# The B product of every fourth state group made on TensorE in the last batch of a selective-scan kernel

### What does this kernel compute?

```python
xn = layernorm(x)
u, gate = split(xn @ W_in.T)
u = silu(conv(u) + conv_b)                      # 4 taps over the steps
dt, B, C = split(u @ Wx.T)                      # 32, 16, 16; each is then RMS-normalised
delta = softplus(dt @ Wdt.T + dt_bias)
# for each step t, channel d and state n:
state[d, n] = exp(delta[d] * A[d, n]) * state[d, n] + (delta[d] * u[d]) * B[n]
y[d] = sum over n of state[d, n] * C[n]
s = ((y + u * D_param) * silu(gate)) @ W_out.T
out = x + s * silu(xn @ expert_w[e].T + expert_b[e])     # e: the expert of the token
```

### What was edited?

In batch 3 (CROSSED_BATCHES) the B product of each unit's fourth chunk (CROSSED) is made on TensorE. It needs w = delta times u with the steps on the partitions: TensorE transposes it for each pair of units (WT) and ScalarE copies it out (WA). It also needs, for each of the four states and two blocks of 128 steps, a diagonal matrix of B: TensorE transposes the normalised projections once (BT), ScalarE copies the four columns out (BC) and scales the identity by them (BD) into the quarter of the B buffer that these chunks no longer read. A product is then two jobs of two matmuls of 512 columns (PB), and ScalarE copies each job's bank into the state buffer (PA). The chunks that GpSimd makes go from 24 to 22: units 14, 27 and 29 leave, unit 28 joins. The experts' bias has one buffer where it had two, with a semaphore of its own; its load for the next tile is issued once the add of the tile before is done. Many steps of the table move by one to a few, and the order of the kinds of tasks in a step (FIRST) changes.

The diff, with most rows of the step table left out:

```diff
...
 
 R_STATE, R_U, R_DELTA, R_YD = 6, 12, 4, 16
 POOLED = 1
+CROSSED, CROSSED_BATCHES = CH - 1, (3,)
 PRODUCT_AHEAD = 3
 
 
...
 SUM = 2
 
 
-POOLED_UNITS = (1, 3, 4, 5, 6, 8, 10, 11, 12, 13, 14, 16, 17, 18, 19, 21, 22, 23, 24, 26, 27, 29, 30, 31)
-B_LOAD_AT = ((26, 28, 29, 29), (29, 30, 27, 29), (30, 31, 27, 31))
+POOLED_UNITS = (1, 3, 4, 5, 6, 8, 10, 11, 12, 13, 16, 17, 18, 19, 21, 22, 23, 24, 26, 28, 30, 31)
+B_LOAD_AT = ((26, 28, 31, 31), (29, 30, 27, 29), (28, 31, 30, 29))
 AT = {
-    "U": (3, 5, 9, 20, 32, 35, 38, 51, 64, 79, 81, 82),
-    "UA": (5, 7, 10, 22, 34, 37, 40, 53, 66, 80, 83, 84),
-    "UC": (5, 7, 11, 22, 34, 37, 40, 53, 66, 80, 83, 84),
+    "U": (3, 5, 9, 20, 32, 35, 38, 51, 64, 80, 81, 82),
+    "UA": (5, 7, 10, 22, 34, 37, 40, 53, 66, 81, 83, 84),
+    "UC": (5, 7, 11, 22, 34, 37, 40, 53, 66, 81, 83, 84),
     "SU": (23, 23, 23, 23, 53, 53, 53, 53, 85, 85, 85, 85),
     "X": (23, 53, 86),
     "XS": (24, 54, 87),
...
-    "D": (2, 7, 15, 25, 30, 40, 49, 56, 63, 72, 80, 88, 91, 103, 110),
-    "DX": (3, 7, 17, 25, 31, 41, 49, 58, 64, 73, 80, 90, 95, 105, 110),
-    "DW": (5, 12, 18, 27, 35, 43, 52, 59, 66, 75, 82, 92, 99, 107, 114),
+    "D": (2, 7, 15, 24, 30, 40, 49, 56, 63, 70, 80, 88, 91, 103, 109),
+    "DX": (3, 7, 17, 25, 31, 41, 49, 58, 65, 73, 80, 91, 95, 105, 112),
+    "DW": (3, 12, 18, 27, 35, 43, 53, 59, 66, 75, 84, 92, 99, 107, 115),
-    "Y": (6, 10, 14, 18, 22, 26, 30, 34, 38, 41, 46, 50, 54, 58, 62, 66, 69, 74, 78, 83, 85, 90, 94, 98, 103, 106, 109, 114, 117, 121, 125, 128),
-    "B": (11, 20, 26, 35, 43, 52, 57, 68, 76, 83, 91, 101, 109, 116, 123),
+    "Y": (6, 10, 13, 18, 22, 26, 30, 34, 38, 41, 46, 50, 55, 57, 62, 66, 69, 74, 78, 83, 85, 90, 94, 98, 103, 106, 109, 114, 117, 121, 125, 128),
+    "B": (11, 20, 26, 35, 42, 53, 59, 68, 76, 83, 91, 101, 109, 116, 123),
-    "E": (13, 14, 18, 22, 24, 27, 30, 31, 33, 40, 43, 44, 47, 52, 56),
-    "EV": (14, 16, 20, 22, 26, 28, 31, 32, 34, 40, 44, 47, 48, 53, 57),
+    "E": (14, 15, 18, 22, 24, 27, 30, 32, 33, 40, 43, 44, 47, 52, 56),
+    "EV": (15, 16, 20, 22, 26, 28, 31, 32, 34, 40, 44, 47, 48, 53, 57),
-    "OM": (64, 68, 76, 77, 87, 89, 100, 100, 109, 115, 121, 123),
+    "OM": (64, 68, 76, 77, 87, 89, 95, 99, 108, 115, 120, 122),
+    "BT": (89,),
+    "BC": (90,),
+    "BD": (95,),
+    "WT": (94, 102, 110, 117),
+    "WA": (95, 103, 111, 118),
+    "PB": (95, 97, 99, 100, 103, 104, 107, 108, 111, 112, 115, 116, 118, 120, 123, 124),
+    "PA": (96, 98, 99, 101, 105, 106, 108, 109, 113, 114, 116, 117, 119, 121, 124, 125),
...
         return [(kind, b, tt) for b in range(BATCHES) for tt in range(TB)]
     if kind in ("CH", "RT", "RO", "RP", "OR", "OF"):
         return [(kind,)]
+    if kind in ("BT", "BC", "BD"):
+        return [(kind, b) for b in CROSSED_BATCHES]
+    if kind in ("WT", "WA"):
+        return [(kind, BP * b + p) for b in CROSSED_BATCHES for p in range(BP)]
+    if kind in ("PB", "PA"):
+        return [(kind, JT * b + j, h) for b in CROSSED_BATCHES for j in range(JT) for h in range(2)]
     if kind == "OQ":
         return [(kind, 1), (kind, 0)]
     count = {"Y": UNITS, "B": PAIRS - 1, "BA": PAIRS - 1, "SG": BATCHES, "SF": BATCHES - 1, "SC": TT}.get(kind, 2)
...
 PLAN = [(q, TIMES[q]) for q in range(-1, LAST + 1)]
 ORDER = [t for _, ts in PLAN for t in ts]
 
-PE_KINDS = ("T", "U", "X", "XM", "D", "G", "RT", "XT", "E", "B", "O", "OP")
+PE_KINDS = ("T", "U", "X", "XM", "D", "G", "RT", "XT", "E", "B", "O", "BT", "WT", "PB", "OP")
 JOBS = [t for t in ORDER if t[0] in PE_KINDS]
 
 SPARE_BANKS = {("U", 2): "yp", ("U", 3): "wp", ("T", 2): "dA0 low", ("T", 3): "dA0 high", ("T", 5): "dA1 low"}
...
     return q % CH == POOLED and q // CH in POOLED_UNITS
 
 
+def crossed(q):
+
+    return q // (CH * JT) in CROSSED_BATCHES and q % CH == CROSSED
+
+
+def on_tensor(chunks):
+
+    return sum(map(crossed, range(chunks)))
+
+
 def b_loads(b, c):
 
     return 16 * (b if c == 0 else b + 1)
...
 
 def on_vector(chunks):
 
-    return chunks - on_gpsimd(chunks)
+    return chunks - on_gpsimd(chunks) - on_tensor(chunks)
 
 
 def on_gpsimd(chunks):
...
         ud = sb("ud", [P, 2, STEPS])
         wsb = sb("wsb", [P, 2 * STEPS])
         st = sb("st", [P, R_STATE, CW])
+        wt = sb("wt", [P, 2, TB, P])
+        bt = sb("bt", [P, TB, NC])
         bb = sb("bb", [P, STATES * STEPS])
+        diag = bb[:, CROSSED * CW:(CROSSED + 1) * CW].rearrange("p (t n c) -> p t n c", t=TB, n=NC)
         cb = sb("cb", [P, STATES * STEPS])
         gt = sb("gt", [P, 2, TB, CHAN])
         ygt = sb("ygt", [P, 2, TB, P])
         yd = sb("yd", [P, R_YD, STEPS])
         xg = sb("xg", [P, 2, HID])
         xgt = sb("xgt", [P, KT, P])
-        ebr = sb("ebr", [P, 2, HID])
+        ebr = sb("ebr", [P, HID])
         yr = sb("yr", [P, HID])
         fg = sb("fg", [P, TB, HID])
         xr = sb("xr", [P, TB, HID])
...
         l_c = [sem(f"l_c{c}") for c in range(CH)]
         l_xg = [sem(f"l_xg{s}") for s in range(2)]
         l_e = [sem(f"l_e{s}") for s in range(2)]
+        l_eb = sem("l_eb")
         l_xr = [sem(f"l_xr{t}") for t in range(TB)]
         l_fg = [sem(f"l_fg{t}") for t in range(TT)]
 
...
 
         filled = {n: sem(f"filled_{n}") for n in PE_KINDS + ("LG", "BL", "OR", "OQ", "OL")}
         freed = {n: sem(f"freed_{n}") for n in PE_KINDS[:-1] + ("LG", "BL")}
+        diag_done = sem("diag_done")
         cleared, zeroed, const_half = sem("cleared"), sem("zeroed"), sem("const_half")
         var_done, rstd_done, xn_done = sem("var_done"), sem("rstd_done"), sem("xn_done")
         ua_done, tap_done = sem("ua_done"), sem("tap_done")
...
                 sp.wait_ge(s_bc, 16 * (b + 1))
                 last = CH * JT * b - CH + c
                 if which == 0:
+                    if c == CROSSED and b in CROSSED_BATCHES:
+                        return
                     if b:
                         sp.wait_ge(wb_done, on_vector(last + 1))
                     if b and c == POOLED:
...
                     sp.wait_ge(freed["E"], k - 1)
                 e = sp.value_load(ek[0:1, k:k + 1], min_val=0, max_val=EXPERTS - 1)
                 sp.dma_start(ew[:, s, :, :], exp_w[bass.ds(e, 1), :, :, :].rearrange("o p k h -> (o p) k h")).then_inc(l_e[s], 16)
-                sp.dma_start(ebr[:, s, :], exp_b[bass.ds(e, 1), :].broadcast_to([P, HID])).then_inc(l_e[s], 16)
+
+            def load_expert_bias(k):
+                if k:
+                    sp.wait_ge(freed["E"], k)
+                e = sp.value_load(ek[0:1, k:k + 1], min_val=0, max_val=EXPERTS - 1)
+                sp.dma_start(ebr[:, :], exp_b[bass.ds(e, 1), :].broadcast_to([P, HID])).then_inc(l_eb, 16)
 
             def store_expert_tile(k):
                 sp.wait_ge(freed["E"], k + 1)
...
                         for k in range(2):
                             load_expert_tokens(k)
                             load_expert_weights(k)
+                            if k == 0:
+                                load_expert_bias(0)
                     if t[0] == "XA" and t[1] + 2 < ETILES:
                         load_expert_tokens(t[1] + 2)
                     if t[0] == "EV":
                         store_expert_tile(t[1])
+                        if t[1] + 1 < ETILES:
+                            load_expert_bias(t[1] + 1)
                         if t[1] + 2 < ETILES:
                             load_expert_weights(t[1] + 2)
                         if t[1] == ETILES - 1:
...
                         if p:
                             pool.wait_ge(wp_done, p)
                             pool.wait_ge(pb_done, on_gpsimd(2 * CH * p))
+                        if (p - 1) // BP in CROSSED_BATCHES and p > BP * CROSSED_BATCHES[0]:
+                            pool.wait_ge(filled["WT"], p - BP * CROSSED_BATCHES[0])
                         nc.gpsimd.tensor_tensor(wsb[:, :], pair(dl, p, R_DELTA), pair(ur, p, R_U), ALU.mult).then_inc(w_done, 1)
                     if t[0] == "SC":
 
...
 
                 softplus_out(1, spx_done, spe_done, spl_done)
 
+            def diagonals(b):
+
+                act.wait_ge(freed["BT"], CROSSED_BATCHES.index(b) + 1)
+                if b == CROSSED_BATCHES[0]:
+                    act.wait_ge(wb_done, on_vector(CH * JT * b))
+                else:
+                    act.wait_ge(filled["PB"], 2 * on_tensor(CH * JT * b))
+                for tt in range(TB):
+                    for n in range(NC):
+                        last = nc.scalar.activation(diag[:, tt, n, :], ident, ACT.Copy, scale=bt[:, tt, n:n + 1])
+                last.then_inc(diag_done, 1)
+
             def table(name):
 
                 nc.scalar.preload_act_table_set(name)
...
                         continue
                     if q >= 0 and t[0] in silus and (not at or tasks[at - 1][0] not in silus):
                         table("silu_and_others")
-                    job = {"TA": "T", "UA": "U", "XS": "X", "GA": "G", "XA": "XT", "BA": "B", "DX": "D"}.get(t[0])
```

(57 more changed lines are left out.)

### Where does the old version spend its time?

One profiled execution on the slowest core, in us unless ns is written; L12 is line 12 of the kernel. 1 busy time (PEld: TensorE's weight loads), 2 busy tenths in 40 slices (PEclk: granted clock), 3 DMA queues, 4 the chain that ended last, 5 costly groups with the idle time before them and its releaser, 6 DMA issues. The chain is left out here.

```text
span 533.2 us, 7038 instructions
## 1 busy us (share of the span) xinstructions
PE 441.3 (83%) x2192; PEld 322.3 (60%) x2192; DVE 495.0 (93%) x474; ACT 372.6 (70%) x806; POOL 423.3 (79%) x221
## 2 busy tenths in 40 slices
PE   6989998789889999988994868988778645776896
PEld 5858666556656667655653655866657534765664
DVE  3779879999989999899999999999999999999994
ACT  1463756767987856576898966769988756885550
POOL 1025648999966658899977999997889999999992
PEclk9985999999999999999997999999998886868998
DMA  8628502565427990437006710002003512000003
GB/s 275 257 86 323 206 0 100 210 236 167 168 101 297 309 361 31 139 138 252 26 2 247 246 41 0 21 20 80 1 22 98 219 35 85 20 1 0 21 1 98
DMA packets 21332, 65.85 MB, mean 124 GB/s; under 512 B 2768, under 2 KB 3024, under 8 KB 19120
## 3 DMA queue, kind: packets, MB, share of 16 engines
q1 hardware_dynamic: 18192, 56.50, 30.3%
q0 software_dynamic: 2256, 8.13, 4.2%
q10 hardware_dynamic: 848, 0.79, 0.5%
HBM read 53.22 MB, written 12.19 MB: 123 GB/s over the span
## 5 line engine op out<-in xcount | busy, mean ns | idle before, releaser
L519 POOL TENSOR_TENSOR st<-st,cb 128x1024 f32<-128x1024 f32 x127 | 298.0, 2365 | 41.0 <-DVE st L830 31.9
L830 DVE TENSOR_TENSOR_SCAN st<-dA,st 128x1024 f32<-128x1024 f32 x128 | 290.2, 2277 | 4.3 <-ACT dA L620 4.0
L620 ACT ACTIVATE dA<-dl,ch 128x255 f32<-128x255 f32 x512 | 212.6, 465 | 64.5 <-DVE st L830 64.0
L1048 PE MATMUL yp<-cst,st 128*128 128x128 f32 x1024 | 137.6, 288 | 22.6 <-POOL st L519 22.6
L1048 PEld LDWEIGHTS yp<-cst,st 128*128 128x128 f32 x1024 | 123.5, 150 | 36.4 <-POOL st L519 29.5
L819 DVE TENSOR_TENSOR st<-wp,bb 128x1024 f32<-128x1024 f32 x104 | 124.8, 1200 | 2.5 <-DMA bb<-bc_by_state 1.2
L1045 PE MATMUL mp<-wg,xnt 128*128 128x512 f32 x128 | 60.1, 615 | 4.8 <-DVE ur L864 2.3
L1045 PE MATMUL mp<-shared,yd 128*128 128x256 f32 (+1 forms) x224 | 61.7, 429 | 1.1 <-DVE gt L1029 0.8
L1045 PE MATMUL mp<-shared,xgt 128*128 128x512 f32 x120 | 54.5, 597 | 2.8 <-DVE yr L1021 2.3
L510 POOL TENSOR_TENSOR st<-wsb,bb 128x1024 f32<-128x1024 f32 x24 | 56.8, 2367 | 0.0
L1045 PE MATMUL mp<-xnt,wu 128*128 128x256 f32 x224 | 50.5, 380 | 1.6 <-DVE fg L1029 1.6
(11 more groups left out here) (124 smaller groups left out, 400.6 us busy)
## 6 DMA issues: line engine op xcount, KB each, us to landing
shared<-in_exp_w SPq DMA_DIRECT2D x15, 1024.0 KB, 5.2
cb<-bc_by_state SPq DMA_DIRECT2D x16, 512.0 KB, 6.6
bb<-bc_by_state SPq DMA_DIRECT2D x15, 512.0 KB, 4.8
tokens_by_expert<-xr POOLq DMA_DIRECT2D x1, 3840.0 KB, 12.9
xg<-tokens_by_expert SPq DMA_DIRECT2D x15, 256.0 KB, 5.8
ebr<-in_exp_b SPq DMA_DIRECT2D x15, 256.0 KB, 6.0
expert_rows<-yr SPq DMA_DIRECT2D x15, 256.0 KB, 2.0
shared<-in_x SPq DMA_DIRECT2D x8, 256.0 KB, 8.4
```

Source lines behind the costliest of these rows:

```text
L519: nc.gpsimd.tensor_tensor(st[:, q % R_STATE, :], st[:, q % R_STATE, :], cb[:, c * CW:(c + 1) * CW], ALU.mult).then_inc(cm_done, 1)
L620: last = nc.scalar.activation(dA[q % 2][:, n * STEPS + 1:(n + 1) * STEPS], dl[:, i % R_DELTA, 1:STEPS], ACT.Exp, scale=ch[:, j, at:at + 1])
L830: nc.vector.tensor_tensor_scan(st[:, q % R_STATE, :], dA[q % 2][:, :], st[:, q % R_STATE, :], 0.0, ALU.mult, ALU.add).then_inc(scan_done, 1)
L1048: return nc.tensor.matmul(o, src, ident, is_transpose=True, start=start, stop=stop, skip_group_check=True)
```

### How fast was the old version?

| | before |
|---|---|
| time, median of 3 | 536.88 us |
| time of the profiled execution | 534.96 us |
| its span | 533.2 us |
| VectorE (DVE) busy | 495.0 us, 93% |
| TensorE (PE) busy | 441.3 us, 83% |
| GpSimd (POOL) busy | 423.3 us, 79% |
| ScalarE (ACT) busy | 372.6 us, 70% |
| mean granted TensorE clock | 0.933 |

### What happened to the run time?

The kernel now needs 1.0% more time.

The changed kernel takes 542.5 us (median of 4 runs, 540.94 to 543.94), the kernel before beside it 536.56 us (4 runs, 536.1 to 539.79). The ratio is 1.0104 with a 95% interval of 1.0076 to 1.0133, so the change costs 1.04%, about 5.6 us. The profiled execution took 540.94 us, with a span of 539.1 us.

A forecast was written before the change was run, and what follows sets the result against it. With VectorE relieved, GpSimd was taken to limit the last stretch, TensorE and ScalarE having room on average. The terms -2.4 - 2 + 1.2 + 1 gave -2.2 us from 536.9; the prediction was 534.5 us, range 529 to 541.

The forecast's parts named there:

- Single bias buffer: Expert tiles in neighbouring steps: the load can start only when the add before has read the buffer, perhaps 1 us more.
- Unit 14 no longer pooled: Between 130 and 230 us VectorE, busy 95.3 of 100 us, takes the extra product, costing 1.2 us.
- The gain of the last batch: Last batch, GpSimd taking over as limit: it gives GpSimd's 2.4 us and perhaps 2 us of its idle time.
- VectorE's relief of 8.4: Last batch: VectorE loses eight B products and gets one back from GpSimd, 7 x 1.2 us = 8.4 us less.
- The rival that was named: Last batch: TensorE delays sums, ScalarE's evictions delay exponentials, about 1 us per eight units, 543 us; slower by over 1%: 0.14.
- TensorE's load: 405 to 525 us: 32 matmuls at 0.63 us and 16 transposes at 0.31 add some 25 us, about 113 of 120.

### Why was the prediction wrong?

The forecast was 534.5 us, a small gain (its own terms, -2.2 us from 536.9, give 534.7), with 541 us as the upper end; measured were 542.5 us, 1.04% slower. The main cause is not the diagonal product but what the change altered ahead of the last batch: the single buffer for the experts' bias, and a step table that was moved there too. With two bias buffers and the old steps put back together, and the last batch left as changed, the kernel took 536.38 us, the time of the kernel before (ratio 0.9996, interval 0.9975 to 1.0017). Put back alone, the two buffers took off 0.47% (540.28 us) and the old steps, with unit 14 made on GpSimd again, 0.67% (539.29 us): 2.5 and 3.6 us, each known to some 2 us by the intervals. Together they are the whole loss.

- **Single bias buffer: forecast +1 us, measured +2.1 and +2.5 us.** The mechanism was seen rightly, the load can start only behind the add that reads the buffer, but it was mis-sized. From the end of one add to the start of the next went 4.9 us (180.26 to 185.12 us in the trace after): 1.1 us until SyncE had issued the store of the rows and then the bias, and 3.75 us until the add could start. Between two adds in neighbouring steps VectorE has 3.3 us of other work. The changed table has three such pairs, and each waited, 1.0, 1.6 and 1.4 us. Two buffers put back in the changed kernel gave 2.5 us; one buffer alone in the kernel before, which has two such pairs, cost 2.1 us (538.94 us against 537.03, by the ratio 1.0039).
- **Moved steps: no term in the forecast, measured +3.6 us together with unit 14.** This is the step that failed most. The sum priced the work that was added and removed, and took the retimed table as free. Putting back 42 steps, two loads of B, the order of kinds and unit 14 gave 539.29 us. Parts of it show in the trace. Early on, a small copy of VectorE fell beside a product of GpSimd and took 2.31 us in place of 0.22, for a slip of 1.1 us against the kernel before; with two bias buffers and the new steps it is 1.2 us, and no kernel with the old steps has it. One add moved from step 14 to 15, next to that at 16, which makes the third wait for the bias, 1.0 us. And one task that gates a unit's finished sum (Y) moved from step 58 to 57, where VectorE stood 1.17 us for a sum of TensorE's that it had not waited for before. No single step was put back alone, so these are readings of traces.
- **Unit 14 no longer pooled: forecast +1.2 us, borne out by the trace.** With the buffers and the steps put back and only unit 14's product left on VectorE, the first 64 chunks took 259.7 us, against 258.4 with that product on GpSimd too. The time (536.69 us, ratio 0.9999 against 0.9996) is too coarse to confirm it. The forecast read the price from 130 to 230 us, but the product lies near 275; there too VectorE was nearly full (39.0 of 40 us from 250 to 290 in the kernel before).
- **The gain of the last batch: forecast 4.4 us, of VectorE's relief of 8.4; in the trace 3.0 between the scans.** The forecast let GpSimd limit the batch, and that held up to 490 us: with the last batch alone changed GpSimd was busy 83.9 of 85 us there. The scans of chunks 92 to 127 took 113.0 us where they took 116.0.
- **The end: missed in the sum.** The forecast carried this gain through to the end. Behind the last scan 1.8 us were lost again (13.4 to 15.2 us). From about 490 us on the chain is TensorE's, job behind job, and leaving out half of every diagonal product took 3.2 us off, 0.6 of it behind the last scan. How much of the 1.8 us the steps moved within the last batch cost was not tried. The rival that was named, TensorE delaying the sums, is real, but it took from the gain and made no loss: with the last batch alone changed the time is that of before. It was priced at 543 us (about 1 us in each of eight units would be 545), near the measured time; that nearness is luck, as the runs put the loss down to other causes.
- **TensorE's load: forecast +25 us, measured +10.5 us in 405 to 525 us.** The forecast multiplied the mean duration of a 512-column instruction (0.63 us) by 32; the trace has 64 instructions of 256 columns, as many columns in all. These durations overlap: in the kernel before 26 such instructions had 12.6 us busy, 0.48 us each, and in the kernel after four of 256 columns take 0.87 us in the chain, so 0.43 us for 512 columns, at full clock. For a pipelined engine the busy time over the count, or the chain, gives the price, not the mean of one. The new groups show 17.6 us (diagonal products) and 2.7 us (transposes of w) busy, 20.3 in all; the engine's busy time grew by only half of that, since groups overlap and the old ones took less at the higher clock: the granted clock rose from a mean of 0.86 to 0.91 in that window, with TensorE busier.

### What carries over to other kernels?

When a change needs memory and takes it from a double buffer elsewhere, look up the closest pair of uses of that buffer and compare the reload, from the release to the landing, with the gap; the gap here was 3.3 us and the reload 4.9. A step table that is retimed along with a change is a change of its own: measure it apart, and read the whole span, since here the loss lay before the part that the change was about. And when two engines are relieved, ask which one carries the end: the scans of the last batch took 3.0 us less and 1.8 us of that were lost behind the last scan, where TensorE, already nearly full before (35.8 of the 38 us up to 528 us), works job behind job.

### What did the runs show of the hardware that was not expected?

A tiny operation of VectorE can take as long as a product of GpSimd. In the kernel before, from GpSimd's and VectorE's timelines:

```profile
58.84 2.36 POOL L519 TENSOR_TENSOR st<-st,cb 128x1024 f32<-128x1024 f32 x1 [0.36 <-DVE st L830]
...
59.10 2.18 DVE L885 TENSOR_TENSOR fg<-fg 128x64 f32<-128x64 f32 x1
```

and in the kernel after, where the steps fall a little otherwise:

```profile
58.76 0.25 DVE L959 TENSOR_TENSOR fg<-fg 128x64 f32<-128x64 f32 x1
58.88 2.38 POOL L559 TENSOR_TENSOR st<-st,cb 128x1024 f32<-128x1024 f32 x1
59.04 2.30 DVE L960 SCALAR_TENSOR_TENSOR fg<-fg,cst 128x64 f32<-128x64 f32 x1
```

The same 64-column operation takes 0.25 us when it starts ahead of GpSimd's product and 2.18 us when it starts behind it, and it ends with it (61.28 against 61.20 us); the next one, 0.22 us in the kernel before, takes 2.30 us in its place. The Trainium skill, "SBUF — State Buffer", section "Who interferes with whom", says that a VectorE instruction with both inputs in SBUF contends with a GpSimd instruction that reads SBUF, and that one with a single SBUF input does not, outside of the modes that use two ports. The traces agree on both: VectorE's B products, one input of which is w in PSUM, take 1.20 us in every kernel, beside a GpSimd that is busy most of the time. One input alone is no safeguard, though: early in the kernel after, a copy of 64 columns from SBUF to SBUF took 2.31 us beside a GpSimd product, and 0.22 us with the old steps, where no product ran beside it. No run here shows in which mode it ran.
